# The second layer's router in two halves, its first pair staged from PSUM, and two dummy matmuls fewer

**Trace summary.** The page is one execution under the profiler, slowest core; times in us unless marked ns, Lnnn a source line. Parts: engine busy times, 40 slices in busy tenths (PEclk is TensorE's granted clock), DMA queues, the critical chain, the costliest instruction groups (busy, mean ns, idle before and its releaser), DMA issues.

```text
span 347.3 us, 6113 instructions
## 1 busy us (share of the span) xinstructions
PE 306.0 (88%) x1592; PEld 243.6 (70%) x1592; DVE 229.8 (66%) x786; ACT 180.9 (52%) x538; POOL 120.5 (35%) x136
## 2 busy tenths in 40 slices
PE   1994767899989999999989259999999999999996
PEld 1783655598857777788767225588888787878874
DVE  4899988847362333342586486368888878768756
ACT  3768837672236454556166600267667567765310
POOL 1114233600444333443122002656553046665500
PEclk9998756999999999999999756599999999999999
DMA  8793000389322211113994000323222012222297
GB/s 245 241 411 157 0 0 3 96 385 362 96 62 62 60 32 61 62 59 115 414 430 150 30 0 15 93 78 87 80 76 63 0 59 81 93 92 77 92 335 270
DMA packets 15312, 44.51 MB, mean 128 GB/s; under 512 B 3120, under 2 KB 9520, under 8 KB 14640
## 3 DMA queue, kind: packets, MB, share of 16 engines
q1 hardware_dynamic: 9200, 30.67, 23.2%
q0 software_dynamic: 4608, 12.59, 11.4%
q10 hardware_dynamic: 1472, 0.87, 1.0%
HBM read 34.68 MB, written 9.44 MB: 127 GB/s over the span
## 4 chain that ended last, share of the span: by engine, by line
PE 72%; DVE 12%; DMA 5%; issue 3%; ACT 3%; POOL 2%; SPq 1%; DVEq 0%; ACTq 0%; POOLq 0%
PE bank L1369 56%; PE bank L1366 12%; DMA space<-results 3%; PE bank L1698 2%; DMA space<-in_ctxt 2%; PE bank L1614 2%; PE bank L1685 1%; POOL xr L522 1%; DVE space L894 1%; DVE amq L848 1%; SPq L436 1%; DVE space L932 1%; DMA results<-space,result_i 1%; ACT ln L553 1%; DVE qsc L905 1%
## 5 line engine op out<-in xcount | busy, mean ns | idle before, releaser
L1369 PE MATMUL bank<-space 128*128 (+4 forms) x650 | 160.0, 387 | 2.7 <-DVE space L925 1.4
L1369 PEld LDWEIGHTS bank<-space 128*128 128x128 f32 (+1 forms) x650 | 110.5, 186 | 27.4 <-issue 3.8
L483 POOL DMA_INDIRECT space<-ln_rows,token_i x48 | 45.7, 952 | 83.6 <-PE bank L1366 34.2
L1224 DVE SCALAR_TENSOR_TENSOR space<-space,keep,bank 128x256 f32 x86 | 41.3, 480 | 40.0 <-PE bank L1369 24.2
L1366 PE MATMUL bank<-cst,space 128*128 128x128 f32 (+1 forms) x285 | 54.4, 287 | 12.9 <-DMA space<-in_ctxt 7.3
L490 POOL DMA_INDIRECT results<-space,result_i x48 | 46.7, 973 | 54.7 <-DVE space L1224 54.4
L1366 PEld LDWEIGHTS bank<-cst,space 128*128 128x128 f32 (+1 forms) x285 | 38.6, 148 | 25.5 <-issue 11.8
L695 ACT ACTIVATE space<-space 128x128 f32<-128x128 f32 x71 | 22.1, 311 | 41.8 <-DVE space L1244 41.8
L1244 DVE TENSOR_SCALAR space<-bank 128x256 f32<-128x256 f32 x71 | 30.2, 426 | 15.4 <-PE bank L1369 12.8
L653 ACT COPY space<-space 128x256 f32 x86 | 35.5, 413 | 1.3 <-ACT space L647 0.8
L701 ACT COPY space<-bank 128x128 f32<-128x128 f32 (+1 forms) x86 | 24.7, 288 | 18.6 <-PE bank L1366 18.0
(11 more groups left out here) (199 smaller groups left out, 389.5 us busy)
## 6 DMA issues: line engine op xcount, KB each, us to landing
space<-in_w SPq DMA_DIRECT2D x1, 6528.0 KB, 19.8
space<-in_w SPq DMA_DIRECT2D x1, 6144.0 KB, 19.2
space<-results SPq DMA_DIRECT2D x8, 512.0 KB, 7.6
space<-in_gu SPq DMA_DIRECT2D x1, 3520.0 KB, 11.6
ln_rows<-ln SPq DMA_DIRECT2D x8, 256.0 KB, 10.6
space<-results SPq DMA_DIRECT2D x8, 256.0 KB, 5.1
space<-in_dn0a SPq DMA_DIRECT2D x1, 1408.0 KB, 15.5
xr<-in_x SPq DMA_DIRECT2D x4, 256.0 KB, 6.2
```

Source lines behind the costliest of these rows:

```text
L483: nc.gpsimd.indirect_dma_start(xg[:, j % RING, :], None, ln_rows[f], bass.IndirectOffsetOnAxis(ap=token_i[:, j:j + 1], axis=0)).then_inc(i ...
L1224: nc.vector.scalar_tensor_tensor(out_tile, out_tile, keep[:, s:s + 1], bank[6 + s % 2][:, 0:D], ALU.mult, ALU.add).then_inc(t_y[f], 1)
L1369: return nc.tensor.matmul(dst, lhsT, rhs, start=start, stop=stop)
```

**Timings so far.**

- median of 3 runs: 349.69 us (348.36 to 349.85)
- the profiled execution's own time: 349.18 us
- its span in the profile: 347.3 us
- TensorE matmuls, busy: 306.0 us (88%)
- VectorE, busy: 229.8 us (66%)
- ScalarE, busy: 180.9 us (52%)
- GpSimd, busy: 120.5 us (35%)
- mean granted clock of TensorE: 0.931 of full speed
- chain that ended last, by engine: PE 72%, DVE 12%, DMA 5%, issue 3%, ACT 3%

**Task.**

```python
def _L1_ffn_ref(hidden, router_w, expert_bias, gate_w, up_w, down_w, shared_...):
    K, E, ALPHA = 4, 32, 7.0
    ...
    logits = flat @ router_w.T
    scores = jnp.sqrt(jax.nn.softplus(logits))
    _, idx = jax.lax.top_k(scores + expert_bias, K)
    topv = jnp.take_along_axis(scores, idx, axis=1)
    topv = topv / (topv.sum(axis=-1, keepdims=True) + 1e-20)
    ...
    # each expert: g = clip(x @ wg.T), u = clip(x @ wu.T); out += p * (silu(g) * u @ wd.T)
x = x + jnp.tanh(g_xattn[1]) * _L1_xattn_ref(_layernorm(x), ...)
x = x + jnp.tanh(g_ffn[1]) * _L1_ffn_ref(_layernorm(x), ...)
```

**Patch.** The logits of tiles 0 to 3 and 4 to 7 go to banks of their own, and each step of the scores, up to the search for the largest, is issued for a half at a time, on ScalarE and VectorE in an interleaved order. The table of exponential and logarithm is loaded after layer norm 3's first batch instead of after its last. The product of the one-hot tiles with the place goes from VectorE to ScalarE in the second layer. The first pair's xT is copied from PSUM by `stage_first` in both layers, instead of from the kept copy in SBUF. Before the pairs of the second layer stand three dummy matmuls for five.

```diff
-        logits_bank = [row_bank, bank[4]]
+        logits_bank = [[row_bank, row_bank], [bank[4], bank[5]]]
...
+            def stage_first(F):
+
+                act.wait_ge(t_xT_psum[F.f], 1)
+                nc.scalar.copy(xT[:, 0, :, :].rearrange("p c s -> p (c s)"), bank[0][:, 0:D]).then_inc(t_xT[F.f], 1)
...
                 if not started:
+                    stage_first(F)
                     for i in range(EARLY):
                         keep_tile(F, i)
...
-            normalise_and_turn(3)
-
+            normalise(3, 0)
             nc.scalar.preload_act_table_set("natural_log_exp_and_others")
-            act.wait_ge(logits, 2)
-            lg = bank[4][:, 0:NT * F1.n].rearrange("p (t e) -> p t e", t=NT)
-            nc.scalar.activation(rt[:, 0], lg, ACT.Abs).then_inc(r_abs, 1)
...
+            normalise(3, 1)
+            keep_lnT(3, 0)
+            normalise(3, 2)
+            keep_lnT(3, 1)
+            normalise(3, 3)
+            keep_lnT(3, 2)
...
+            def logits_abs(h):
+                act.wait_ge(logits, h + 2)
+                lg = logits_bank[1][h][:, 0:HALF * F1.n].rearrange("p (t e) -> p t e", t=HALF)
+                nc.scalar.activation(rt[:, 0, tiles_of(h), :], lg, ACT.Abs).then_inc(r_abs, 1)
...
+            logits_abs(0)
+            keep_lnT(3, 3)
+            logits_exp(0)
+            sum_ln(0)
+            logits_abs(1)
+            logits_exp(1)
+            softplus_ln(0)
+            sum_ln(1)
+            root_of_ln(0)
+            softplus_ln(1)
+            root_of_ln(1)
             nc.scalar.preload_act_table(ACT.Silu)
+            act.wait_ge(one_ready, 2)
+            n1 = F1.packed * F1.chosen * NT
+            nc.scalar.activation(at_tile_flat[:, 0:n1], at_one_flat[:, 0:n1], ACT.Copy, scale=place_in_tile).then_inc(placed, 1)
             pairs(F1)
...
-                nc.vector.tensor_scalar(both[:, 0], ones, place_in_tile, None, ALU.mult)
+                if not F.f:
+                    nc.vector.tensor_scalar(both[:, 0], ones, place_in_tile, None, ALU.mult)
...
+            exp_sum(0)
+            softplus(0)
+            exp_sum(1)
+            softplus(1)
+            scores(0)
+            first_found = find_top(F1, biased, range(HALF))
+            scores(1)
+            found = find_top(F1, biased, range(HALF, NT))
+            dve.wait_ge(dve_chain, found)
+            choose(F1)
...
-                            keep_busy(WARM[layer][b])
+                            keep_busy(WARM[layer][b], 6 if layer == 3 else 5)
...
-            pe.wait_ge(softplus_ready, 1)
+            pe.wait_ge(softplus_ready, 2)
             place_choices(F1)
             keep_busy(WARM_TILES)
             for g in range(F1.chosen):
                 rows_of(F1, g)
...
-            keep_busy(5)
+            keep_busy(3)
```

More of the change, by code:

```diff
@@ L33 @@
 WARM_TILES = 10
+HALF = NT // 2
 FIRST_HALF, SECOND_HALF = slice(0, B // 2), slice(B // 2, B)
@@ L332, in program @@
         r_in = sem("r_in")
+        one_ready = sem("one_ready")
+        placed = sem("placed")
         r_abs = sem("r_abs")
@@ L710, in pairs @@
                     s = i - 1
-                    if (2 if started else 0) <= s < F.pairs:
+                    if (2 if started else 1) <= s < F.pairs:
                         stage_tile(F, s, tiles)
@@ L742, in _ @@
                 if i == 6:
+                    stage_first(F0)
                     keep_tile(F0, 0)
@@ L745, in _ @@
                     tiles0 = load_tiles(mybir.EngineType.Activation, F0, 0)
-                    stage_tile(F0, 0, tiles0)
                 if i == 7:
@@ L751, in _ @@
             normalise_and_turn(2)
-            normalise_and_turn(3)
+            normalise(3, 0)
             nc.scalar.preload_act_table_set("natural_log_exp_and_others")
-            act.wait_ge(logits, 2)
-            lg = bank[4][:, 0:NT * F1.n].rearrange("p (t e) -> p t e", t=NT)
-            nc.scalar.activation(rt[:, 0], lg, ACT.Abs).then_inc(r_abs, 1)
-            act.wait_ge(r_abs, 1)
-            nc.scalar.activation(rt[:, 1], rt[:, 0], ACT.Exp, scale=-1.0).then_inc(r_exp, 1)
-            act.wait_ge(r_sum, 1)
@@ new lines, in tiles_of, with logits_exp @@
+            def tiles_of(h):
+                return slice(HALF * h, HALF * h + HALF)
+            def logits_abs(h):
+                act.wait_ge(logits, h + 2)
+                lg = logits_bank[1][h][:, 0:HALF * F1.n].rearrange("p (t e) -> p t e", t=HALF)
+                nc.scalar.activation(rt[:, 0, tiles_of(h), :], lg, ACT.Abs).then_inc(r_abs, 1)
+            def logits_exp(h):
+                act.wait_ge(r_abs, h + 1)
+                nc.scalar.activation(rt[:, 1, tiles_of(h), :], rt[:, 0, tiles_of(h), :], ACT.Exp, scale=-1.0).then_inc(r_exp, 1)
@@ new lines, in sum_ln, with softplus_ln, root_of_ln @@
+            def sum_ln(h):
+                act.wait_ge(r_sum, h + 1)
+                nc.scalar.activation(rt[:, 3, tiles_of(h), :], rt[:, 2, tiles_of(h), :], ACT.Ln).then_inc(r_ln, 1)
+            def softplus_ln(h):
+                act.wait_ge(softplus_ready, h + 1)
+                nc.scalar.activation(rt[:, 3, tiles_of(h), :], rt[:, 0, tiles_of(h), :], ACT.Ln, bias=tiny[:]).then_inc(root_ln, 1)
+            def root_of_ln(h):
+                act.wait_ge(root_ln, h + 1)
+                nc.scalar.activation(rt[:, 5, tiles_of(h), :], rt[:, 3, tiles_of(h), :], ACT.Exp, scale=-0.5).then_inc(root_exp, 1)
@@ L1034, in _, with find_top, choose @@
             layer_norm(1, last_addition)
-            def choose(F, values):
-                e, k = F.n, F.chosen
-                for t in range(NT):
+            def find_top(F, values, tiles):
+                e = F.n
+                for t in tiles:
                     ins = nc.vector.max(top[:, t, :], values[:, t, 0:e])
                 link(ins)
-                for t in range(NT):
+                for t in tiles:
                     ins = nc.vector.max_index(topi[:, t, :], top[:, t, :], values[:, t, 0:e])
-                link(ins)
+                return tick(ins)
+            def choose(F):
+                e, k = F.n, F.chosen
                 link(nc.vector.tensor_copy(topb[:, 0:k, :], topi[:, :, 0:k].rearrange("p t k -> p k t")))
@@ L1092, in at_tiles @@
                 both = at_tile_flat[:, 0:2 * m * n].rearrange("p (v m i) -> p v m i", v=2, m=m)
-                link(nc.vector.tensor_tensor(one, upto_b[:, 0:m, :].unsqueeze(2).to_broadcast([P, m, k, NT]),
-                                             tile_b[:, 0:k, :].unsqueeze(1).to_broadcast([P, m, k, NT]), ALU.is_equal))
+                nc.vector.tensor_tensor(one, upto_b[:, 0:m, :].unsqueeze(2).to_broadcast([P, m, k, NT]),
+                                        tile_b[:, 0:k, :].unsqueeze(1).to_broadcast([P, m, k, NT]),
+                                        ALU.is_equal).then_inc(one_ready, 1)
+                dve.wait_ge(one_ready, F.f + 1)
                 ones = at_one_flat[:, 0:m * n].rearrange("p (m i) -> p m i", m=m)
-                nc.vector.tensor_scalar(both[:, 0], ones, place_in_tile, None, ALU.mult)
+                if not F.f:
+                    nc.vector.tensor_scalar(both[:, 0], ones, place_in_tile, None, ALU.mult)
                 nc.vector.tensor_tensor(both[:, 1], ones, choice_b[:, 0:n].unsqueeze(1).to_broadcast([P, m, n]), ALU.mult)
@@ L1284, in _ @@
             e = F0.n
-            lg = logits_bank[0][:, 0:NT * e].rearrange("p (t e) -> p t e", t=NT)
+            lg = row_bank[:, 0:NT * e].rearrange("p (t e) -> p t e", t=NT)
             link(nc.vector.tensor_reduce(rsum[:], lg, AX_X, ALU.max))
@@ L1293, in _ @@
                                          rrec[:].unsqueeze(2).to_broadcast([P, NT, e]), ALU.mult))
-            choose(F0, score)
+            dve.wait_ge(dve_chain, find_top(F0, score, range(NT)))
+            choose(F0)
             front_hidden(F0, 1)
@@ L1328, in _ @@
             layer_norm(3, add_attended)
[L1331 to L1348, removed]
@@ L1349, in _, with half_tiles, exp_sum @@
-            choose(F1, biased)
+            def half_tiles(h):
+                return slice(HALF * h, HALF * h + HALF)
+            def exp_sum(h):
+                at = half_tiles(h)
+                dve.wait_ge(r_exp, h + 2)
+                nc.vector.tensor_scalar(rt[:, 2, at], rt[:, 1, at], 1.0, None, ALU.add).then_inc(r_sum, 1)
+                dve.wait_ge(r_sum, h + 1)
+                return tick(nc.vector.scalar_tensor_tensor(biased[:, at], rt[:, 2, at], -1.0, rt[:, 1, at],
+                                                           ALU.add, ALU.subtract))
@@ new lines, in softplus, with scores @@
+            def softplus(h):
+                at = half_tiles(h)
+                lg = logits_bank[1][h][:, 0:HALF * F1.n].rearrange("p (t e) -> p t e", t=HALF)
+                dve.wait_ge(r_ln, h + 1)
+                link(nc.vector.scalar_tensor_tensor(rt[:, 5, at], lg, 0.0, rt[:, 3, at], ALU.max, ALU.add))
```

(22 more changed lines are left out.)

**Forecast.** The prediction took the ScalarE/VectorE chain before the second layer's first pair as the bound. Savings of 1.2, 0.3, 0.9 and 0.4 us make 2.8, less 0.4 for the clock: 2.4 us off 349.69, so 347.3 us, range 345.4 to 349.2.

**Outcome.** Change in run time: -0.98%.

| | before | after |
|---|---|---|
| median | 349.77 us (4 runs, 348.36 to 350.18) | 345.89 us (4 runs, 344.98 to 346.52) |
| ratio | | 0.9902, 95% interval 0.9876 to 0.9928 |
| the profiled execution's own time | 349.18 us | 345.53 us |
| its span | 347.3 us | 343.7 us |
| mean granted clock of TensorE | 0.931 | 0.943 |

The kernel is faster by 3.9 us by the medians, 3.4 us by the ratio. All medians here are of fast runs; one run of 350.81 us in the experiments, over 1.5% above the fastest of its kernel, is left out. ScalarE and VectorE are a little busier than before, because halves cost them more instructions. TensorE is 4.0 us less busy; the two dummies fewer are 0.9 us of it, and the rest is already a sign of its clock.

A forecast was written before the change was run, and what follows sets the result against it.

The forecast's parts named there:

- After the chain TensorE is almost without a gap, so what the chain ends earlier the kernel ends earlier.: Last normalisation to second layer's first pair: TensorE waits for a ScalarE/VectorE chain, so time saved there shortens the kernel.
- The halves save 1.2 us, and VectorE becomes the limit.: Router, last kept lnT to end of index search: half-sized steps end it at about 199.8 us for 201.03, 1.2 us saved.
- The product on ScalarE keeps only 0.3 us of 0.49.: Before the rows' matmuls: the 0.49 us multiplication leaves VectorE, but ten dummies end about then, so 0.3 us is kept.
- Two dummies fewer give 0.9 us.: Before the second layer's pairs: dropping two of five 0.46 us dummies saves 0.9 us, the first gathered tile being there.
- Staging from PSUM gives 0.4 us.: Second layer's first pair: the 0.41 us staging copy leaves its path, of which 0.4 us counts.
- The clock's rise comes no earlier while the pairs begin earlier, so 0.4 us are lost.: TensorE's clock around the first pairs: if its rise stays put, more pairs run at half speed, 0.4 us lost.
- The strongest way to a slower kernel: Clock rises fall one 4 us stretch later; rows' matmuls and two more pairs at half speed, 4.5 us more, 351.4 us.
- The sum without the clock: Savings from router halves, product, fewer dummies and staging up to the first pair, 2.8 us before the clock's 0.4 us loss.

The follow-up runs named there:

- product on VectorE: The changed kernel with the second layer's product of one-hot tiles and place put back on VectorE; 346.69 us median (7 runs), ratio 0.9922.

**Why the kernel became faster, and why the prediction's range held while its term for the clock was wrong.**

The change makes the kernel 3.9 us faster (349.77 to 345.89 us, ratio 0.9902 with 0.9876 to 0.9928) by two causes. The serial chain between the last kept lnT and the second layer's first pair is 2.72 us shorter, and TensorE comes back to full speed 6.7 us earlier, in the microsecond from 219 instead of at 226, which shortens the pairs by 1.76 us from 105.16 to 103.40. Together that is 4.48 us up to the last addition of a pair; 3.6 us of it show in the span of the profile. The forecast had been 2.4 us less, 347.3 us, in a range of 345.4 to 349.2 that held the time. That it held it is in part luck: the sum had the sign of the clock's term wrong, and had all 4.5 us of the trace arrived in the time, it would have been 345.2 us, just outside.

**"After the chain TensorE is almost without a gap, so what the chain ends earlier the kernel ends earlier."** Right, and shown from the other side: with the first half's search done a second time in the changed kernel, the chain was 1.29 us longer and the kernel took 347.48 us for 345.89.

**"The halves save 1.2 us, and VectorE becomes the limit."** Right: the way from the last kept lnT to the mask (of each token's chosen experts, for which TensorE's prefix sums wait) went from 11.39 to 10.17 us, and half-sized instructions took 0.30 us for 0.44. The profile's chain stays on VectorE from 194.2 us to the mask. The searches took 2.5 us in all for the 2.3 that were assumed. Taking the table load out of the chain can by itself be at most 0.18 us of the 1.22, since before it ended at 193.15 us and the last router matmul at 192.98; the two were not run apart. The load also cost nothing in its new place: 1.28 us from 184.29 us, and ScalarE's next normalisation began at 185.58 us, as before (185.61). The Trainium skill, "ScalarE: Activation LUTs", section "What ACT_TABLE_LOAD costs", gives 1283 ns for the load and 1380 ns of drain with each change of set. The trace agrees on the load. The drain is not to be seen here: ScalarE's instruction before the load ended 0.02 us ahead of it, and the next one began 0.01 us behind its end.

**"The product on ScalarE keeps only 0.3 us of 0.49."** The size is right, 0.31 us (6.31 to 6.00), the reason is not. The ten dummies in front of the matmuls that make the sorted rows were to end just when these could start; in the trace after they ended at 206.91 us and TensorE then sat idle 1.06 us for VectorE. As the clock had risen under them, ten took 3.39 us for 4.39. Of the missing 0.18 us one half went because VectorE's remaining product, with nothing like it ahead, took its whole 0.69 us, where before it followed the other and added 0.60; the other half is the time from the first one-hot of the places to the first of the rows' matmuls, 0.14 us for 0.05.

**"Two dummies fewer give 0.9 us."** The transposes did begin 0.88 us earlier. But the third gathered tile then had not landed and TensorE waited 0.49 us for it. With five dummies put back into the changed kernel the first pair began 0.69 us later, the trace was 0.39 us longer up to the last addition, and the time was 345.63 us against 345.89: no difference that can be measured. This term was too large: 0.69 us reached the first pair and 0.4 us the last addition.

**"Staging from PSUM gives 0.4 us."** 0.31 us with three dummies (2.32 to 2.01), 0.47 us with five (1.85): about right.

**"The clock's rise comes no earlier while the pairs begin earlier, so 0.4 us are lost."** This is the step that failed, in sign. The forecast took the rise as fixed in time and let the pairs move away from it, at a price of 0.4 us that had no sum behind it. The rise moved by 6.7 us and the first pair by 2.76, and the term was a gain of 1.76 us. What moved it was mainly the earlier mask. Counted from the last kept lnT, half speed ended at 34.2 us before. With an early mask (10.2 us behind that lnT) it ended at 27.0 to 27.7 us in all four traces, and with a late one (11.4 us) at 30.2 to 34.2 in the three without added dummies. With the halves and the product alone, five dummies and the old staging, the pairs took 103.21 us and the kernel 346.76 us, 2.7 us less than before. With only the new start of the pairs (staging from PSUM, three dummies for five) they took 104.58 us and the kernel 347.58 us, so the start had a share in it too. With the halves' saving given back by a second search half speed ended 2.0 us behind the first pair for 0.6, the mean granted clock was about 0.935 for 0.940 to 0.944, and the pairs grew by 0.54 us. That the clock by itself can be worth this much was shown without any change to the chain: the kernel before with 40 more dummy matmuls in TensorE's idle time kept its chain to the mask (11.38 us) and its pairs fell to 103.32 us, 347.86 us in all.

The traces fit a simple rule: what counts is how long half speed lasts once real pairs run. Before it was 4.6 us, with the new start alone 2.7, with the second search 2.0, and 0.6 or less in the other five. The pairs took 105.16, 104.58, 103.94 and 103.10 to 103.71 us in that order. Against the mean of the five, 103.35 us, that is 0.3 to 0.5 us lost for every microsecond, an estimate from one trace each. That it is less than half a microsecond may come from the waits between the pairs' stages; that was not tested. Of the speeds themselves the Trainium skill, "TensorE: Matmul & The Clock Gate", section "Wait — 56ns, not 53.3ns?", states 426.7 ns from start to start for 512 columns at 1.2 GHz and 215.7 ns at 2.4 GHz. The traces agree: ten dummies of 512 columns took 4.39 us at half speed before, 0.44 us each, and 39 of them 8.58 us at full speed with the 40 added, 0.22 us each.

The strongest way to a slower kernel that had been named was a rise that comes one stretch of 4 us later. The clock was the right thing to look at, and it went the other way. The sum without the clock, 2.8 us, came out as 2.72 in the trace; with the measured gain of 1.76 in place of a loss of 0.4 it would have been 4.5 us, the trace's number, of which the timed executions show 3.4 to 3.9.

What stays open: why the clock rises and falls where it does behind the router. TensorE ran at half speed in two stretches there. The first began while it was idle for the mask. It lasted 13.7 us in the three traces with the late mask and no added dummies and 10.2 us in the four with the early mask, so full speed came back at 205.7 us after the change and at 209.0 before. The second, behind or inside the rows' matmuls, lasted 13.7 us before and 6.8 in the changed kernel and with the halves alone. It lasted 10.2 us in the other five, two of them with an early mask (five dummies, product on VectorE); in these two it also began earlier, 17.5 and 17.3 us behind the last lnT, for 20.0 to 20.9 in the other traces without added dummies. So the early mask brought its end forward in every trace, but not in one way. The parts were also not additive in the trace: 3.48 us with the halves alone and 1.72 us with the start alone, 4.48 us together, since the clock's gain can be had only once.

**What to carry to other kernels.**

Where TensorE stands idle long enough to lose its clock in front of a dense stage, price the serial chain twice: once for its own length, and once for the half-speed time that is left when the dense stage begins. Read the clock in single microseconds around that point before you assume that its rise stays where it was. Dummies in front of a gathered tile's first use can hide behind the gather: two fewer brought the first pair forward by 0.69 us here and changed no time that could be measured. Splitting a chain between two engines gains until one of them is the limit, and half-sized instructions of 0.30 us for 0.44 set that limit early.

**What the runs showed that was not expected.**

- The unchanged first part of the program does not always take the same time: the last lnT was kept between 190.90 and 192.90 us in eight traces of kernels that are the same up to there but for the first layer's staging and the router. Single profiles therefore are compared by stretches and not by absolute marks.
- The mean granted clock differs between executions of one kernel: in 40 executions of the kernel before it was 0.931 in 29, and 0.926 to 0.941 in the others. The four fastest of the first 18 had 0.941, 0.941, 0.926 and 0.931, so it explains the scatter only in part.
- The mean granted clock also counts stretches that the change does not touch. In the profiled execution with the halves and the product alone it was 0.950, more than the changed kernel's 0.943, with the same two half-speed stretches behind the router (10.2 and 6.8 us); a stretch that begins at 43 to 46 us, far ahead of the router, lasted 10.2 us there and 13.7 us in the kernel before and in the changed one.
- TensorE fell to half speed while it was busy: before, between 212 and 213 us, in the midst of the rows' narrow matmuls (32 of 64 columns from 209.54 us), with no idle time since they began.
